# First attention: 64-row score products in pairs and keys in four equal banks; last attention and feed-forward fused into two blocks

## What was changed

In the first attention the keys are laid out in four banks of 401 columns (three of 400 keys and a column of -1e30, one of 401). The last 64 features are no longer stood twice: rows 0 to 63 hold the keys of two banks and rows 64 to 127 those of the other two, so a tile's score product over them is a pair of 64-row matmuls, in three products (high-high, high-low, low-high) for each bank. All twelve of a tile stand together, at the end of its first half and the start of its second. The load of these features is halved, and so is the splitting of them. TensorE's loop over batch elements is written out. In the stage of the queries, heads are kept in their own 64 rows instead of beside zeros.

In the last quarter the bias of a projection is added by GpSimd instead of a matmul, the two layer norms ahead of the last attention become one, its weights are loaded during the second cross-attention into tiles that are free by then, normalization goes tile by tile, the scaling and rounding of the feed-forward's weights is spread over other steps, the feed-forward is one block with the projection and its layer norm, its rounding is shared by ScalarE and VectorE, and the output is stored tile by tile.

```diff
+KB = M // 4
+KW = KB + 1
+M0 = 4 * KW
+def bank_keys(n):
+    return 2 * KB * (n % 2) + KB * (n // 2), KB + n // 3
...
-        self.ah, self.al, self.bh, self.bl = (sb(f"{tag}_{n}", [P, M + 1], BF16) for n in ("ah", "al", "bh", "bl"))
+        self.ah, self.al = (sb(f"{tag}_{n}", [P, M + 1], BF16) for n in ("ah", "al"))
+        self.bh, self.bl = (sb(f"{tag}_{n}", [P, 2 * KW if natural else M + 1], BF16) for n in ("bh", "bl"))
...
-        s = 64 * (n - 2)
-        sp.dma_start(c.stB[s:s + 64, :], d["ctxT"][bass.ds(b, 1), P:DC].rearrange("o p c -> (o p) c")).then_inc(c.turned_in, 16)
+        s, r = 64 * (n - 2), slice(0, 2 * KB) if n == 2 else slice(2 * KB, M)
+        sp.dma_start(c.stB[s:s + 64, 0:r.stop - r.start], d["ctxT"][bass.ds(b, 1), P:DC, r].rearrange(
+            "o p c -> (o p) c")).then_inc(c.turned_in, 16)
...
 # queries
-                            for a, (wt, q) in enumerate(((wkh, qzh), (wkh, qzl), (wkl, qzh))):
-                                mm = pe.matmul(pK[:, n % 4, :], wt[:, p - 1, w], q[:, r, h, :],
-                                               start=(a == 0), stop=(a == 2))
-                            mm.then_inc(qk_mm, 1)
+                            for a, (wt, q) in enumerate(((wkh, qh), (wkh, ql), (wkl, qh))):
+                                for h in range(2):
+                                    s = slice(64 * h, 64 * h + 64)
+                                    mm = pe.matmul(pK[:, 2 * part + h, :], wt[s, p - 1, w], q[s, r, :],
+                                                   start=(a == 0), stop=(a == 2))
+                                    if a == 2:
+                                        mm.then_inc(qk_mm, 1)
...
 # first attention, TensorE
-                    def scores(t, j):
+                    def scores(t, half):
...
-                        for a, (q, k) in enumerate(((qa[0], c.ah), (qa[0], c.al), (qa[1], c.ah), (qb, c.bh), (qb, c.bl))):
-                            mm = pe.matmul(pS[:, s:s + w], q, k[:, s:s + w], start=(a == 0), stop=(a == 4))
-                        if j in (1, 3):
-                            mm.then_inc(s_done, 1)
+                        pair = (2 * half, 2 * half + 1)
+                        wide = ((qa[0], c.ah), (qa[0], c.al), (qa[1], c.ah))
+                        tall = ((qb[0], c.bh), (qb[0], c.bl), (qb[1], c.bh))
+                        def first_features(begins):
+                            for n in pair:
+                                s, w = bank_keys(n)
+                                for a, (q, k) in enumerate(wide):
+                                    mm = pe.matmul(banks[:, n, 0:w], q, k[:, s:s + w], start=(begins and a == 0),
+                                                   stop=(not begins and a == 2))
+                            return mm
+                        def last_features(begins):
+                            for a, (q, k) in enumerate(tall):
+                                for n in pair:
+                                    w, r = bank_keys(n)[1], slice(64 * (n % 2), 64 * (n % 2) + 64)
+                                    mm = pe.matmul(banks[:, n, 0:w], q[r], k[r, KB * half:KB * half + w],
+                                                   start=(begins and a == 0), stop=(not begins and a == 2))
+                            return mm
+                        parts = (first_features, last_features) if half == 0 else (last_features, first_features)
+                        parts[0](True)
+                        mm = parts[1](False)
+                        mm.then_inc(s_done, 1)
...
-                bodies(pe, body)
+                for b in range(0, B, 2):
+                    body(b, b == 0, b == B - 2)
...
-                            act.activation(prob[:, k, :], pS[:, 0:M], ACT.Exp, bias=nmax[:, k:k + 1], scale=SCALE,
+                            act.activation(prob[:, k, :].rearrange("p (n c) -> p n c", n=4), banks[:, :, 0:KW], ACT.Exp, bias=nmax[:, k:k + 1], scale=SCALE,
...
-                        dve.tensor_reduce(mx[:, half:half + 1], pS[:, a:z], AX_X, ALU.max, negate=True).then_inc(mx_done, 1)
+                        dve.tensor_reduce(mx[:, half:half + 1], banks[:, 2 * half:2 * half + 2, 0:KW], AX_XY, ALU.max, negate=True).then_inc(mx_done, 1)
...
 # last attention
-        layer_norm(nc, m, "ln4b", m.xn, x2, x2T, (m.late["a1_gamma"][:, :], m.late["a1_beta"][:, :], "a1"))
...
+                    load_weights(m, d, sp, "ff")
...
-                    w.scales(dve, m)
...
+                    loaded(m, dve, "ff")
+                    w.scales(dve, m, 0)
+                    sums(0)
+                    sums(1)
+                    normalize(0)
+                    sums(2)
+                    normalize(1)
+                    sums(3)
+                    normalize(2)
+                    normalize(3)
...
-        project(nc, m, "ap", kT, m.late["a1_wo"], m.late["a1_bo"][:, :], src=o, w=w)
+                lambda act, g: w.scale(act, m, 0, g))
+        l1_ffn(nc, m, d, w, o, kT, out)
...
 # feed-forward, rounding of the hidden layer
-                for n in range(0, FC, 2):
-                    for k, (a, b2, op0, op1) in enumerate(((sc[:, 1, 0:1], 32767.0, ALU.mult, ALU.min),
-                                                           (-32768.0, MAGIC, ALU.max, ALU.add), (MAGIC, None, ALU.subtract, ALU.mult))):
...
+                for n in range(FC + 1):                                                            # ScalarE
+                    if n < FC:
+                        act.activation(hid[:, n, :], hid[:, n, :], ACT.Copy, scale=sc[:, 1:2]).then_inc(by_step, 1)
+                    if n >= 1:
+                        act.wait_ge(whole, n)
+                        act.activation(hid[:, n - 1, :], hid[:, n - 1, :], ACT.Copy, scale=dq[:, 1, n - 1:n]).then_inc(q_done, 1)
...
+                for n in range(FC + 1):                                                            # VectorE
+                    if n < FC:
+                        dve.wait_ge(by_step, n + 1)
+                        dve.tensor_scalar(hid[:, n, :], hid[:, n, :], MAGIC, MAGIC, ALU.add, ALU.subtract).then_inc(whole, 1)
+                    if n >= 1:
+                        dve.wait_ge(q_done, n)
+                        dve.tensor_tensor(hl[:, n - 1, :], hid[:, n - 1, :], upper(n - 1, slice(0, TOK)),
+                                          ALU.subtract).then_inc(hl_done, 1)
```

More of the change, by code:

```diff
@@ L480, in body @@
                         if t < T2:
-                            for j in range(4):
-                                scores(t, j)
+                            for half in range(2):
+                                scores(t, half)
                         if least <= t - LAG < T2:
@@ L971, in _ @@
                     v4 = kv[:, :, D:2 * D].rearrange("p t (h e) -> p t h e", h=H)
+                    one = m.small[0:96, SMALL["onehot"]:SMALL["onehot"] + H]
+                    pool.tensor_copy(m.late["onehot"][:, :, :], one.unsqueeze(2).broadcast_to([96, H, NQ])).then_inc(m.onehot_made, 1)
                     pool.wait_ge(kv_done, TT)
@@ L1662, in l1x @@
         l1x_tiles(nc, m, d, c0, oT)
[L1663 removed]
+        project(nc, m, "xp", oT, m.late["x1_wo"])
 MAGIC = 1.5 * 2 ** 23
@@ new lines, in __init__, with scales @@
+        self.scaled = [sem(f"ff_scaled{n}") for n in range(2)]
+        self.rounded = [sem(f"ff_rounded{n}") for n in range(2)]
+        self.id_done, self.w_t, self.w_c = (sem("ff_" + n) for n in ("id_done", "w_t", "w_c"))
+    def scales(self, dve, m, n):
+        w = m.late[("ff_w_in", "ff_w_out")[n]]
+        link = chained(dve, self.chain[n])
+        link(dve.tensor_reduce(self.am[:, n, :], w[:, :, :], AX_X, ALU.max, apply_absolute_value=True))
+        link(dve.tensor_scalar(self.dq[:, n, :], self.am[:, n, :], 1e-8, 1 / 127.0, ALU.max, ALU.mult))
+        link(dve.reciprocal(self.rs[:, n, :], self.dq[:, n, :]))
@@ L1758, in by_head @@
+            gamma, beta = (m.small[:, SMALL[n]:SMALL[n] + KC] for n in ("gamma", "beta"))
             def by_head(a, n):
@@ L1761, in l1_attn, with _, tokens, turn_qk @@
             with nc.Block() as block:
+                @block.sync
+                def _(sp):
+                    load_weights(m, d, sp, "ff")
                 @block.tensor
                 def _(pe):
+                    def tokens(t):
+                        return slice(P * t, P * t + P)
+                    def turn_qk(t):
+                        pe.wait_ge(qk_done, t + 1)
+                        if t >= 2:
+                            pe.wait_ge(kq_out, t - 1)
+                        for n in range(4):
+                            mm = pe.transpose(pT[:, t % 2, P * n:P * n + P], qk[:, t, P * n:P * n + P], m.ident[:, :])
+                        mm.then_inc(kq_mm, 1)
+                    def values(t):
+                        for c in range(KC):
+                            mm = pe.matmul(pv[:, t, :], xvT[:, c, tokens(t)], m.late["a1_wv"][:, c, :], start=(c == 0),
```

(87 more changed lines are left out.)

591 lines of the change are left out of this document (294 added, 297 removed).

## What the kernel has to compute

```python
# x: (8, 64, 256), ctx_768: (8, 1601, 192); every sub-layer reads layernorm(x)
x = x + L0_xattn(layernorm(x), ctx_768)     # first attention
x = x + L0_attn(layernorm(x))               # gated linear attention
x = x + L0_ffn(layernorm(x))                # mixture of experts
x = x + L1_xattn(layernorm(x), ctx_768)
x = x + L1_attn(layernorm(x))
x = x + L1_ffn(layernorm(x))

def L0_xattn(x, context):                   # 16 heads of 64
    q, k, v = x @ Wq, context @ Wk, context @ Wv      # split into heads
    attn = softmax(q k^T * 64 ** -0.5)
    return (attn v) @ Wo + bo

def L1_attn(x):                             # 16 heads of 16
    x_norm = layernorm(x) * gamma + beta
    q, k = l2_normalize(x_norm @ w_q), l2_normalize(x_norm @ w_k)   # by head
    v = x @ w_v
    resonance = 0.5 + 0.5 * tanh((q k^T - 0.27) * 15)
    gate_q, gate_k = (0.25 + 0.75 * sigmoid(a . g) for a, g in ((q, g_q), (k, g_k)))
    return ((resonance * gate_q * gate_k) v) @ w_o + b_o

def L1_ffn(x):
    # W_in and W_out rounded to 8 bits by a scale of each row or column;
    # x and hidden rounded to 16 bits by one scale, the largest magnitude of all
    hidden = gelu(q16(x) @ q8(W_in) + b_in)
    return q16(hidden) @ q8(W_out) + b_out
```

## Where the time went without the edit

| | us |
|---|---|
| time, median of 3 runs (1177.32 to 1189.61) | 1182.37 |
| profiled execution, its own time | 1175.56 |
| span of the profiled execution | 1173.6 |
| TensorE busy, matmuls | 989.1 |
| VectorE, ScalarE, GpSimd busy | 677.4, 585.8, 668.3 |
| probabilities, exponential (L505), mean of one | 1.597 |
| bf16 copy of the probabilities (L512), mean of one | 1.542 |
| result evictions by ScalarE (L519), two a tile, mean of one | 0.259 and 0.269 |
| maxima of 1024 and of 577 columns (L538), mean of one | 1.225 and 0.757 |
| bias products of the second cross-attention's projection (L658), in all | 3.4 |
| largest magnitude of the weights (L1690), of one matrix | 2.29 |
| copy of 128 x 512 of the hidden layer by ScalarE (L1986), mean of one | 0.626 |
| low part of the hidden layer by GpSimd (L1992), mean of one | 1.508 |

### Its profile

The page is one execution under the profiler, slowest core; times in us unless marked ns, Lnnn a source line. Parts: engine busy times, 40 slices in busy tenths (PEclk is TensorE's granted clock), DMA queues, the critical chain, the costliest instruction groups (busy, mean ns, idle before and its releaser), DMA issues. The chain is left out here.

```text
span 1173.6 us, 24842 instructions
## 1 busy us (share of the span) xinstructions
PE 989.1 (84%) x9230; PEld 672.6 (57%) x9230; DVE 677.4 (58%) x1460; ACT 585.8 (50%) x912; POOL 668.3 (57%) x370
## 2 busy tenths in 40 slices
PE   5889999998999999978857778888888888875754
PEld 2357777776777777744444445566556566543422
DVE  4834554554545544423765666667667678428657
ACT  4645445544455455423524256657657656324522
POOL 5357787877787876520318136778678677521004
PEclk9999999999999999988877898999989899557778
DMA  9268989988998976703002174442443423002000
GB/s 301 70 144 179 183 170 188 184 177 161 175 178 173 188 163 128 127 20 144 2 1 57 43 187 105 120 110 66 120 101 75 109 53 77 1 26 105 1 1 18
DMA packets 243267, 129.97 MB, mean 111 GB/s; under 512 B 223139, under 2 KB 224054, under 8 KB 241974
## 3 DMA queue, kind: packets, MB, share of 16 engines
q1 hardware_dynamic: 243158, 128.43, 48.8%
HBM read 52.09 MB, written 0.52 MB: 45 GB/s over the span
## 5 line engine op out<-in xcount | busy, mean ns | idle before, releaser
L410 POOL TENSOR_TENSOR pl<-prob,ph 128x1601 bf16<-128x1601 f32 x64 | 207.3, 3239 | 121.6 <-ACT ph L512 118.0
L1340 POOL TENSOR_TENSOR x_low<-x_prob 128x1024 bf16<-128x1024 f32 (+1 forms) x128 | 199.0, 1573 | 111.3 <-ACT x_prob L1530 95.0
L468 PE MATMUL pU<-ctx_nh,pth 128*128 128x192 bf16 (+1 forms) x832 | 205.6, 247 | 4.2 <-DMA ptl<-pl 4.2
L505 ACT ACTIVATE prob<-pS,nmax 128x1601 f32<-128x1601 f32 x64 | 102.2, 1597 | 208.8 <-DVE nmax L545 208.8
L468 PE MATMUL pU<-ctx_nh,ptl 128*128 128x192 bf16 (+1 forms) x832 | 205.4, 247 | 0.0
L468 PE MATMUL pU<-ctx_nl,pth 128*128 128x192 bf16 (+1 forms) x832 | 205.3, 247 | 0.0
L453 PE MATMUL pS<-ctx_ah,quA 128*128 128x512 bf16 (+1 forms) x512 | 162.6, 334 | 11.8 <-ACT prob L505 5.6
L538 DVE TENSOR_REDUCE mx<-pS 128x1 f32<-128x1024 f32 (+1 forms) x128 | 124.5, 991 | 30.1 <-PE pS L453 27.4
L555 DVE TENSOR_SCALAR u<-pU,rinv 128x192 f32<-128x192 f32 x64 | 26.7, 417 | 161.4 <-PE pV L476 159.2
L1606 DVE TENSOR_REDUCE x_pS<-x_pS 128x1 f32<-128x1024 f32 x64 | 78.9, 1232 | 41.4 <-PE x_pS L1406 41.4
L512 ACT ACTIVATE ph<-prob 128x1601 bf16<-128x1601 f32 x64 | 98.7, 1542 | 5.9
(11 more groups left out here) (410 smaller groups left out, 2323.0 us busy)
## 6 DMA issues: line engine op xcount, KB each, us to landing
x_ks<-x_kh SPq DMA_DIRECT2D x128, 100.1 KB, 2.2
stN<-in_ctxn SPq DMA_DIRECT2D x24, 288.0 KB, 3.1
x_ks<-x_kl SPq DMA_DIRECT2D x64, 100.1 KB, 2.4
stB<-in_ctxT SPq DMA_DIRECT2D x16, 400.2 KB, 4.7
x_stA<-in_ctxT SPq DMA_DIRECT2D x8, 800.5 KB, 5.2
x_stB<-in_ctxT SPq DMA_DIRECT2D x16, 400.2 KB, 7.3
stA<-in_ctxT SPq DMA_DIRECT2D x8, 400.5 KB, 3.6
stA<-in_ctxT SPq DMA_DIRECT2D x8, 400.0 KB, 4.1
```

The source lines that it names most:

```text
L410: pool.tensor_tensor(pl[:, k, 0:M], prob[:, k, :], ph[:, k, 0:M], ALU.subtract).then_inc(lo_done, 1)
L468: mm = pe.matmul(pU[:, 0:DC], pr[0:w, k, n, :], cx[0:w, n, :], start=(n == 0 and a == 0), stop=(n == MC - 1 and a == 2))
L505: act.activation(prob[:, k, :], pS[:, 0:M], ACT.Exp, bias=nmax[:, k:k + 1], scale=SCALE, accum_out=rsum[:, t % 4:t % 4 + 1]).then_inc(exp_ ...
L1340: pool.tensor_tensor(low[:, k, chunks, :], prob[:, k, chunks, :], high_bits(k, chunks), ALU.subtract).then_inc(low_done, 1)
```

## Expected

The prediction took a loop through VectorE to hold the first attention's tile at 6.72 us and a serial chain the last quarter. Savings of 6, 5 and 25 us sum to 36: 1146 us, 8 times in 10 between 1129 and 1166.

## Measured

| | before | after |
|---|---|---|
| time, median (us) | 1180.70 (4 runs, 1177.32 to 1189.61) | 1129.83 (4 runs, 1126.25 to 1137.96) |
| profiled execution, its own time | 1175.56 | 1131.92 |
| span of the profiled execution | 1173.6 | 1130.1 |

What follows compares the result with a forecast made beforehand.

Steps and rivals of the forecast that it cites:

- 25 us were forecast: Last quarter, where nothing runs beside the chain: what is cut there counts fully, together 25 us.
- the projection without its bias products: Last quarter, projection: it loses 3.4 us of bias products.
- layer norm to heads: Last quarter, 38.0 us before: one layer norm and one weight maximum go, normalization waits for later-loaded weights; 10 us saved.
- heads to rounding: Last quarter, 41.1 us before: earlier weight work and a shorter chain of scales save 7 us.
- rounding to end: End of the kernel, 22.1 us before: becomes sixteen ScalarE passes of 0.63 us and a tail; 5 us saved.
- a loop of exponential, bf16 copy, evictions, low part and maxima: First attention's tile: a second loop through VectorE takes 6.72 us whatever TensorE does, leaving 0.1 us a tile saved.
- the pairs' 0.35 us: First attention: 64-row matmuls side by side need 787 fewer columns a tile, 0.35 us, 22 us in all; not expected to show.
- the gap of 0.11 us ahead of the first maximum in one tile: First attention: VectorE ends the low part at 306.33, starts maxima at 306.44; hence a loop of 6.72 us against 6.83.
- The first attention and the queries: First attention gives 0.1 us a tile, about 6 us; the queries' stage, with fewer and larger evictions, about 5 us.
- The strongest way to be slower: First attention: paired matmuls run one after the other, 0.7 us more a tile, some 43 us; with late weight load, 1200 us.

## Afterwards

### Why the prediction was right on the whole, and wrong in the first attention

The change made the kernel 51 us faster (1180.7 to 1129.8, ratio 0.957 [0.949, 0.964]); 1146 had been predicted, with a range from 1129 to 1166.

**Main cause.** Half of the gain is the last quarter, a chain of steps that wait for one another up to the end of the kernel. With that part of the change alone the kernel took 1154.7 us, 25.5 less than before (0.979 [0.974, 0.983]); in the full change's trace, the stretch from the second cross-attention to the end went from 134.2 to 107.0 us. The other half lies in the first attention: with nothing but TensorE's loop over batch elements written out, the kernel before took 1172.65 us, 10.3 less (6 to 14). The about 15 us that are left (51 - 25.5 - 10.3, a rough figure, as each of the three is uncertain by 4 us or more) belong to the pairs of 64-row products, the new stage of the queries and what follows the last tile, which no run parted in measured time. In the profiled executions, whose spans differ by 43.5 us, the shares are 27.3 and 16.2.

**The last quarter: sizes right, one reason not.** 25 us were forecast from what the rows of the stages held, and the stages gave 27.3: the projection without its bias products 4.2 (forecast 3.4; it was 3.4 with the last quarter changed alone), layer norm to heads 9.8 (10), heads to rounding 7.9 less 0.2 in the heads themselves (7), rounding to end 5.6 (5). Which edit within a stage gave how much, no run parted. The end of the kernel was forecast as sixteen ScalarE passes of 0.63 us and a tail. The passes did take 0.62 us each, but TensorE ended last: its 64 output products ran without a gap from 1116.40 to 1126.15, 2.65 us beyond the last pass, and about the first 28 of them at a granted clock of 0.50. With all 64-row products of the first attention in the same rows, which leaves this part as it is, the mean clock in these products was 0.85 instead of 0.70, and the part took 15.9 us instead of 16.6.

**The reason given for the tile: wrong.** The prediction said that a loop of exponential, bf16 copy, evictions, low part and maxima takes 6.72 us "whatever TensorE does", so that the pairs' 0.35 us would mostly be hidden and 0.1 us a tile remain. The size came out (6.83 to 6.70 us), the reason didn't. After the change TensorE is busy in 50.00 of 50 us. Its pairs run fully side by side, 0.17 us from one pair of 400-column matmuls to the next, as for a single one; but twice a tile, where it goes from 128-row to 64-row matmuls and back, the next start comes 0.27 us after the last instead of 0.17. Those two pauses are 0.2 of the expected 0.35 us; the 0.13 measured is near what is left. With 0.34 us of products left out, the tile fell to 6.66 us only and TensorE got gaps; with VectorE's low part also moved behind the maxima, it fell to 6.36, which is 6.70 less 0.34, with TensorE packed. So the loop is real, but two terms failed. TensorE was put at 6.83 less 0.35, 6.48 us, below the loop; with its two pauses it stays at 6.70, above it. The loop was put at 6.72 us, by the gap of 0.11 us ahead of the first maximum in one tile; it takes 6.66 us where addresses come from registers and 6.51 where they are constants. In that tile of the kernel before the second maximum waited too (the pair took 1.99 us, against 1.89 where nothing waits), and in the tiles with constant addresses, half of all, the first waited 0.33. That 0.13 came out beside the forecast 0.1 is luck: by these lengths, without the pauses the tile would have gone to 6.66 and 6.51. (The maxima have 802 columns each, not the 804 of the forecast.)

**What wasn't seen: the jump of TensorE's loop.** The first attention and the queries were to give 6 and 5 us and gave 16.2 in the span; most of the difference is here. The diff writes that loop out, and the prediction gave it no price. In the trace of before one interval between exponentials was 10.09 us instead of 6.83, with TensorE idle for 3.3 us and waiting for nothing that the profile shows; with the loop written out, it is 6.82. That alone is 3.3 of the 10.5 us that the 63 intervals lost; the other 62 lost 7.2, 0.12 each. In measured time it is worth 10.3 us (6 to 14). In one trace that kept the loop, the idle time was followed by 5.5 us at a granted clock of 0.50, and the interval took 12.98 us; whether that makes up the difference is open.

**The queries: size right.** The stage's last eviction ended 5.8 us earlier (52.17 to 46.4; 5 were forecast), and the first score product of the first attention started 5.9 us earlier (54.47 to 48.61). The first exponential came only 3.2 us earlier, since TensorE ran the first tile's scores at a granted clock of 0.50, 1.2 GHz (0.33 us from one 400-column matmul to the next, 0.17 later): from the first score product to the first exponential it took 7.3 us, and 4.6 before. That this belongs to the change isn't shown: with nothing but the loop written out, and the queries as before, it took 7.6 us. Nor are the 2.5 us saved behind the last exponential shown to be the change's: with only the order of the 64-row products exchanged that stretch took 47.2 us instead of 44.3, and 45.1 instead of 46.7 with nothing but the loop written out.

**The strongest way to be slower: refuted.** It was that the two matmuls of a pair run one after the other, 0.7 us a tile more than before. With both put in the same rows they do, 0.34 us for two; the tile takes 7.71 us, 0.88 more than before with the two pauses in it, and the kernel 1205.9. In their own halves they take 0.17. (The 1200 us given for this case isn't the sum of its terms: 1182 and 43, less half of the 30 us forecast for the rest, is 1210.)

### What to carry to other kernels

Where two loops lie within a few per cent of each other, read the slack of the shorter one from every wait along it, and in tiles of each kind: here the first gap alone gave 0.11 us, both maxima of that tile 0.18, and the tiles with constant addresses 0.33. To be sure which ends last after a change, lighten the engine and cut the loop, one after the other, and look which of them the period follows. Group matmuls of like row counts, so that the array switches its layout as seldom as it can. When a diff writes a loop out, look in the old trace for the one interval in which the loop turns back.

### What the runs showed of the hardware

- **Halves of the array run on their own.** Two 64-row matmuls in different rows took the time of one (0.17 us for 400 columns at 2.4 GHz), in the same rows twice that. They needn't be issued alternately: issued three and three, they still started two and two, and the tile took 6.71 us against 6.70. The Trainium skill, "TensorE: Matmul & The Clock Gate", in the section The mechanism, says that matmuls keep strictly to the order of the program in start and end; in that run the starts in different rows didn't, and the measurement decides.
- **A switch between 128-row and 64-row matmuls costs 0.1 us** (0.27 instead of 0.17 us between starts), in both directions. The Trainium skill, "TensorEngine Tiling (Array Packing)", in the section Key Properties, says that a change of the tiling mode drains the engine; the trace agrees.
- **The turn back of a long TensorE loop left it idle for 3.2 to 3.3 us**, and in one of two traces (with the last quarter changed alone) the granted clock then was 0.50 for about 5.5 us.
- **In the tiles that VectorE runs in a loop, with addresses from registers, a dependent step started later**: between the end of ScalarE's eviction and VectorE's low part there were 0.18 us or a little more (302.32 to 302.50, with TensorE lightened) in nearly all of them, and 0.03 (476.37 to 476.40, in the changed kernel) in nearly all others. That is as much as the loop's 6.66 us in the ones and 6.51 in the others differ. That the registers are the reason, and not the loop as such, isn't shown.
